# Step 1 of an attention pipeline: the second tile's turned maxima in another PSUM bank, and the matrix products around them in another order

## What was changed

The second block's maxima are turned into bank 1 instead of bank 3. In step 1 V's first product for block 3 comes ahead of the turn, K's products (with the rest of V's) come right behind it, and the shift of block 1 comes behind those and ahead of Q's. The wait of V's first product on `min_done` is dropped for blocks up to 3. Other steps are unchanged.

```diff
+        nmt_second_p = bank[1][:, 0:P // 2].bitcast(F16)
...
-                        smallest(i, nmt_p)
+                        smallest(i, nmt_second_p if isinstance(i, int) and i == 1 else nmt_p)
...
+                def turn_second_minima():
+                    pe.wait_ge(o_done, 1)
+                    pe.wait_ge(max_done, 2)
+                    pe.transpose(nmt_second_p, nm_part[:, :, :].rearrange("p j n -> p (j n)"), ident_h[:, :]).then_inc(nmt_ps, 1)
...
                 def first_values(b, p):
...
-                    after(pe, min_done, b - 1)
+                    if not (isinstance(b, int) and b <= 3):
+                        pe.wait_ge(min_done, b - 1)
...
-                    if live(i, NB) and not (isinstance(i, int) and i == 0):
+                    if live(i, NB) and not (isinstance(i, int) and i <= 1):
                         turn_minima(i)
...
                         first_values(i + 2, p)
-                    if live(i, NB) and not (isinstance(i, int) and i == 0):
+                    if live(i, NB) and not (isinstance(i, int) and i <= 1):
                         shift(i)
+                    if isinstance(i, int) and i == 1:
+                        turn_second_minima()
                     if live(i + 2, NB):
                         keys(i + 2, p)
+                        if isinstance(i, int) and i == 1:
+                            shift(1)
```

## The computation

```python
def xattn(q, kv, Wq, Wk, Wv, Wo, bo):      # q: layernorm(x) 64x256x256, kv: 64x120x192
    H, hd = 8, 32
    qp, kp, vp = q @ Wq, kv @ Wk, kv @ Wv
    qh, kh, vh = (a.reshape(B, -1, H, hd) for a in (qp, kp, vp))
    scores = einsum('bqhd,bkhd->bhqk', qh, kh) * hd ** -0.5
    attn = softmax(scores, axis=-1)
    out = einsum('bhqk,bkhd->bqhd', attn, vh).reshape(B, Lq, 256)
    return out @ Wo + bo
x = x + xattn(layernorm(x), ctx, ...)
x = x + ffn(layernorm(x), ...)             # 256 -> 1024 -> 256, weights ternary, rows quantised
```

## Where the time went without the edit

| what | value |
|---|---|
| runs | 1093.05, 1095.67, 1096.16 us; median 1095.67 us |
| profiled execution: time, span | 1096.1 us, 1094.6 us |
| mean granted TensorE clock | 0.985 |
| busy over the span | PE 88%, DVE 93%, ACT 85%, POOL 66% |
| K's products and the rest of V's, step 0 | from 24.55 to 25.73 us |
| V's first product, steps 0 and 1 | 0.66 us each |
| o_raw (ScalarE's copy of o), step 1 | from 29.77 us, 0.60 us |
| nm_part (maxima), step 1 | from 28.84 us, 2.32 us |
| the turn of the maxima, step 1 | starts at 31.31 us |
| nm_row, nm_t, step 1 | from 31.93 us (0.23) and 32.26 us (0.43) |
| sums on TensorE, step 1 | end at 30.58 us |
| the products that add the maxima, steps 1 to 5 | start at 33.01, 43.70, 52.70, 61.71, 70.72 us |

### Profiler output for the unedited kernel

How to read it: one execution, slowest core, us unless ns; L and a number is a source line. 1 busy time by engine, 2 the same in 40 slices (tenths; PEclk the granted TensorE clock), 3 DMA queues, 4 the chain that set the end, 5 groups by cost and what they waited for, 6 DMA issues and landing times.

```text
span 1094.6 us, 29904 instructions
## 1 busy us (share of the span) xinstructions
PE 958.4 (88%) x9651; PEld 648.0 (59%) x9651; DVE 1021.1 (93%) x1399; ACT 925.1 (85%) x2590; POOL 722.9 (66%) x1056
## 2 busy tenths in 40 slices
PE   6999999999999999999999577877787777877775
PEld 4677767777777777777775335444444444444444
DVE  2699989999999999999999999999999999999997
ACT  5688888888888888888876859999999999999993
POOL 4266666777666666666676567777777777777776
PEclk9999999999999999999999879999999999999998
DMA  6478977575765656666654103223332233223334
GB/s 168 131 166 196 167 160 174 150 171 150 177 161 159 158 158 158 160 157 162 159 141 126 40 19 40 33 34 38 38 38 30 37 38 38 34 33 38 38 39 68
DMA packets 145144, 114.60 MB, mean 105 GB/s; under 512 B 52376, under 2 KB 135576, under 8 KB 145072
## 3 DMA queue, kind: packets, MB, share of 16 engines
q1 hardware_dynamic: 127488, 96.77, 36.6%
q0 software_dynamic: 16864, 16.26, 11.9%
q10 hardware_dynamic: 720, 0.66, 0.2%
HBM read 71.62 MB, written 33.63 MB: 96 GB/s over the span
## 4 chain that ended last, share of the span: by engine, by line
PE 41%; DVE 32%; issue 24%; DVEq 1%; ACT 1%; DMA 1%; ACTq 0%
PE banks L1430 8%; PE banks L1421 8%; DVE gn_low L858 7%; DVE gn_high L858 7%; PE banks L1336 5%; PE banks L1375 4%; PE banks L1384 4%; PE banks L1405 3%; DVE nm_part L745 3%; DVE gn_low L844 2%; PE banks L1395 2%; DVE gn_high L844 2%; PE banks L1361 1%; PE banks L1399 1%; DVE inv_sum L773 1%
## 5 line engine op out<-in xcount | busy, mean ns | idle before, releaser
L1059 ACT ACTIVATE probs<-banks 120x512 f32<-120x512 f32 x256 | 132.2, 602 | 43.6 <-PE banks L1361 43.6
L745 DVE TRANSPOSE_TENSOR_REDUCE nm_part<-banks 128x64 f16<-128x2048 f32 x64 | 148.0, 2312 | 2.4 <-PE banks L1336 2.2
L1107 ACT ACTIVATE g_dev<-g,g_sum 128x1024 bf16<-128x1024 f32 x128 | 149.1, 1165 | 0.0
L1112 ACT ACTIVATE g<-banks,h_dq 128x1024 f32<-128x1024 f32 x128 | 142.5, 1131 | 3.8 <-PE banks L1269 3.6
L1299 PE MATMUL banks<-w_t,g_t 128*128 128x256 bf16 x1008 | 123.8, 277 | 15.4 <-ACT g_t L1145 12.7
L1430 PE MATMUL banks<-wo_sb,o_t 128*128 128x256 f32 x512 | 135.1, 399 | 1.2 <-DVE o_t L887 1.2
L1299 PEld LDWEIGHTS banks<-w_t,g_t 128*128 128x128 f16 x1008 | 95.2, 99 | 54.5 <-issue 26.9
L1263 PE MATMUL banks<-w_t,h_t 128*128 128x512 bf16 x504 | 124.2, 391 | 1.5 <-ACT g L1112 1.5
L1421 PE MATMUL banks<-xt,wq_c 128*128 128x256 f32 x512 | 122.5, 382 | 0.0
L543 POOL COPY h_dq<-h_cl 128x2 f32<-128x2 f32 (+1 forms) x64 | 13.8, 215 | 150.3 <-DVE h_qs L813 149.2
L621 POOL TENSOR_TENSOR g_r<-g_ve,neg_half 128x2 f32<-128x2 f32 x64 | 105.8, 1652 | 1.3 <-ACT g_ve L1128 1.3
(11 more groups left out here) (182 smaller groups left out, 2714.6 us busy)
## 6 DMA issues: line engine op xcount, KB each, us to landing
x_in<-in_x SPq DMA_DIRECT2D x64, 256.0 KB, 4.6
xt<-in_x_t SPq DMA_DIRECT2D x64, 256.0 KB, 3.9
xr<-in_x SPq DMA_DIRECT2D x64, 256.0 KB, 4.3
out<-xr SPq DMA_DIRECT2D x64, 256.0 KB, 4.6
out<-res POOLq DMA_DIRECT2D x62, 256.0 KB, 4.2
ctx_t<-in_ctx_t SPq DMA_DIRECT2D x64, 128.0 KB, 3.6
r_bc<-r_rows SPq DMA_DIRECT2D x63, 128.0 KB, 4.1
w_raw<-in_w_t SPq DMA_DIRECT2D x8, 256.0 KB
```

What stands on the lines that cost most here:

```text
L745: dve.tensor_reduce(nm_part[:, :, 0:C * RB], blocks_p, AX.X, ALU.max, negate=True, apply_transpose=True).then_inc(max_done, 1)
L1059: act.activation(probs[:, p, j, :, :], sc_p[0:KV, j, :, :], ACT.Exp, scale=SCALE).then_inc(probs_done, 1)
L1107: act.activation(g_dev[:, t, :], g[:, p, t, :], ACT.Square, scale=-float(F), bias=g_sum[:, p, t:t + 1], accum_out=g_ssq[:, p, t:t + 1]).th ...
L1112: act.activation(g[:, p, t, :], u_p[t], ACT.Gelu, scale=h_dq[:, b, t:t + 1], accum_out=g_sum[:, p, t:t + 1]).then_inc(gelu_done, 1)
```

## On the chip

Run time stayed within half a per cent, down by 0.2%.

| | before | after |
|---|---|---|
| median of 12 runs each | 1095.58 us | 1092.69 us |
| lowest and highest run | 1092.91, 1097.02 | 1090.56, 1097.19 |
| ratio, 95% interval | | 0.998, 0.997 to 0.9989 |
| span of the profiled execution | 1094.6 us | 1090.8 us |
| mean granted clock of it | 0.985 | 0.986 |

The change makes the kernel faster, by 1.2 to 3.3 us of 1095.6 (0.11 to 0.30%), which lies within 0.3%.

The account below looks back on a forecast made before the run. The prediction took TensorE to bound the attention part; next scores starting at about 35.8 instead of 38.22 us gain 2.4 us (0.22%), with nothing added, giving 1093.3 us, range 1091.3 to 1095.8.

Parts of the forecast that it names:

- TensorE bounds the attention part, and the gain lasts to the end: Attention part: TensorE, busy in all of 40 us, bounds it; time gained in step 1 starts the feed-forward part as much earlier.
- K's products fill the gap and leave the path between the shift and the next scores: Step 1: K's products (1.2 us) run from 31.5 to 32.8 us; Q's products move from 34.99 to 33.4.
- The shift stays where it is: Step 1: the shift stays at 33.0 us, VectorE making nm_row and nm_t as before; exponentials still end at 35.5.
- The next scores start 0.3 us behind the exponentials: End of step 1: exponentials end at 35.5 us, next scores wait for them alone and start about 35.8 instead of 38.22.
- The clock, over half of the forecast gain: Step 1: with the gap filled the clock holds, so Q's products take 1.89 us, not 3.08, and end at 35.3.
- if it fell all the same: Step 1, clock falls despite the filled gap: Q's products end near 36.9 us, about 1 us is left, 1094.7 us.
- The rival, a clock that falls over all of step 2: Step 2: 9.0 us of work at 0.60 cost 6.0 us, ending about 1099.3 us; slower by over 0.3%: chance 0.04.

## Review

### Why the prediction was right, and where it was wrong

The main cause of the measured gain is the new order of the products, with the bank that permits it: at full clock it shortens step 1 by 1.26 us, from 9.01 to 7.75 us between the first score products of steps 1 and 2. The kernel before gave 9.01 us in two executions, the kernel after 7.75 us in two. TensorE bounds this part, so the time should be kept. The measured gain is 1.2 to 3.3 us (ratio 0.998, interval 0.997 to 0.9989), and the 1.26 us lie at its lower end. A half clock that the kernel before had in step 1 in one of three executions can add to it, 1.65 us where it comes.

**TensorE bounds the attention part, and the gain lasts to the end: right in the profiled pair.** TensorE is busy in 40.00 of 40 us between 60 and 100 us after the change too. The profiled executions of before and after were 3.07 us apart at the scores of step 2 and 3.52 us at those of step 63; behind these both took 503.4 to 503.7 us to the end. Other pairs of executions differ in steps 2 to 63 by more than the gain (see the last section), so that it is kept rests on this pair and on the medians.

**K's products fill the gap and leave the path between the shift and the next scores: right, and this is most of it.** The exponentials wait for the shift, and the next scores for the exponentials. Before, K's and Q's products stood between the shift and the next scores, 3.56 us. With K's products moved ahead, 2.57 us are left, and there TensorE waits for the exponentials: they run from 33.03 to 35.09 us, and the scores start at 35.15. That is 0.99 us, as much of K's 1.2 us as the exponentials allow. It needs V's first product in front: with K ahead but V behind the turn, both end after VectorE's mask nm_t, the shift comes 0.57 us later, and the distance is 8.32 us. V in front without K ahead brought nothing over the other bank alone (8.75 us both).

**The shift stays where it is: wrong.** It was forecast at 33.0 us, as before. It came 5.18 us behind the first scores, not 5.45: 0.27 us earlier. Before, V's first product waited for VectorE to read the maxima out of the bank it shares with them, ran from 32.41 to past 33.0 us, and so stood in front of the shift when nm_t was ready at 32.69. With the other bank alone the shift was already at 5.19 us, so this term is the bank's. It was left out of the sum. The new wait, that bank 1 be free of o, cost nothing: ScalarE had read o by 30.2 us and the turn started at 31.15. The Trainium skill, "PSUM — Partial Sum Buffer", section "PSUM bank collisions raise a hardware error", says that two engines must not touch one bank in the same quarter of the partitions at once, which is why such a wait must be there; no run here shows a collision.

**The next scores start 0.3 us behind the exponentials: mis-sized.** It was 0.06 us. With the 0.27 us of the shift and the 0.16 us by which the profiled execution of after reached step 1 earlier, this makes up the difference of forecast and measured start, 35.8 against 35.15 us.

**The clock, over half of the forecast gain: the step that failed.** The profile of before shows TensorE nearly empty for 1.8 us and then a clock of 0.50 from about 34.0 to 37.4 us, while Q's products took 3.08 us instead of 1.89. The prediction read this as belonging to the kernel: with the gap filled the clock would hold, and if it fell all the same, only 1 us would be left. In that one execution the half clock is there: 10.66 us with it, 9.01 without, 1.65 us, as the end of K's products was slow too (1.22 us instead of 0.71). The forecast put the next scores 35.8 - 27.56 = 8.24 us behind the first, so of its 2.4 us 1.65 were the half clock's and only 0.77 the order's, which brought 1.26. But two further executions of the same kernel, with the same gap of 0.73 and 0.89 us, kept a clock of 1.00 and took 9.01 us. Products that nobody uses, laid into the gap, gave 9.01 us as well: filling the gap by itself gained nothing against them. So at one in three the half clock would be worth some 0.55 us on average (1.65 / 3, an estimate from three executions), and the average gain some 1.8 us, within the interval. The Trainium skill, "TensorE: Matmul & The Clock Gate", section "What's actually happening", says that the window of the activity monitor is free-running and isn't reset when a kernel starts. The three executions agree with it in that the same work with the same gap saw the clock fall in one; no run here shows the monitor itself.

**The time.** The forecast was 1093.3 us in a range of 1091.3 to 1095.8, the measured median 1092.69 us. The sum of 2.4 us was near the measured 2.2 us (the ratio), but partly by luck: it counted a half clock that was absent in two of three executions, left out the 0.27 us of the bank, and took 0.3 us for a start that costs 0.06. The rival, a clock that falls over all of step 2, was not seen: 33.9 to 44.0 us ran at 1.00.

**What stays open.** Whether a shorter gap keeps the clock up isn't shown. In none of seven executions with a shorter or filled gap did the clock fall in step 1 (the changed kernel twice; V in front alone; K ahead alone; the other bank alone; two filled gaps), but with one in three for the full gap this can be chance. The measured medians are 2.89 us apart; how much of what exceeds 1.26 us is the clock's, and how much is spread, the runs don't settle. Nor do the times rank the parts of the change: K's products ahead alone, with a distance of 8.32 us, had a ratio of 0.9975, the whole change, with 7.75 us, 0.998.

### What to carry to other kernels

A wait in a pipeline's first steps is worth what stands between its end and the next thing that everything waits for: here moving K's products from behind the shift to ahead of it was worth 1.0 us with V's first product already in front. Moving V's alone was worth nothing, as the shift waited for VectorE's mask either way; with K's moved as well it was worth 0.57 us, as both then fill the same gap. When two uses share a PSUM bank, look for the products that wait for the bank and then stand in front of the critical one. A half clock in a single profile should be looked for in a second profile before it goes into a sum.

### What the runs showed of the hardware that was not expected

The same kernel with the same idle time before it got the half clock in one execution of three: 0.50 for about 3.4 us, behind 1.8 us with 0.22 us of work.

The spread between executions is larger than the change, and it is not in step 1. From the first score product of step 2 to that of step 63 the kernel took 552.69, 553.08 and 551.15 us before, and 552.24 and 553.41 us after. In four of these five executions VectorE waited for the row scales that go through memory in step 13, and this step took 9.85 to 10.87 us between first score products; in the fifth it took 9.00. The waits between 130 and 170 us (waiting and releasing group, us, times, longest), first of the second execution of after:

```profile
DVE q_t L823 <- DMA r_bc<-r_rows: 2.0, 1, 2.0
```

and of the first execution of before:

```profile
DVE q_t L822 <- DMA r_bc<-r_rows: 1.1, 1, 1.1
```

The third execution of before had no such wait, and its 551.15 us are the shortest: that unchanged kernel had a span of 1091.2 us, shorter than the 1092.8 us of the second execution of the changed one. The one trace with only the other bank had no such wait either and took 550.78 us there, while the other four traces with an edit took 552.91 to 557.14 us.
